# Reordering the end of attention: last subtractions, third and fourth value products, and the residual matmuls

**Trace summary.** One profiled execution on the slowest core, in us unless ns is written; L12 is line 12 of the kernel. 1 busy time (PEld: TensorE's weight loads), 2 busy tenths in 40 slices (PEclk: granted clock), 3 DMA queues, 4 the chain that ended last, 5 costly groups with the idle time before them and its releaser, 6 DMA issues.

```text
span 74.8 us, 1297 instructions; the slowest of 8 cores (73.2 to 74.8 us)
## 1 busy us (share of the span) xinstructions
PE 65.1 (87%) x467; PEld 50.1 (67%) x469; DVE 48.7 (65%) x124; ACT 46.1 (62%) x95; POOL 19.3 (26%) x27
## 2 busy tenths in 40 slices
PE   2923999999999999959999999999999999999720
PEld 0301446889679966937699869595746789977610
DVE  4915999999999958395896629562202306998240
ACT  3306999999999004598988866655722439890400
POOL 5900066666625631207097000000000000000020
PEclk9999999999999999999999999999999999999999
DMA  0598898100000000000000000000000000000004
GB/s 7 180 197 278 289 337 284 50 0 0 13 0 0 0 0 0 0 0 4 0 0 9 0 0 0 0 0 0 0 0 9 0 0 0 0 0 9 0 0 140
DMA packets 2022, 3.38 MB, mean 45 GB/s; under 512 B 352, under 2 KB 608, under 8 KB 2016
## 3 DMA queue, kind: packets, MB, share of 16 engines
q1 hardware_dynamic: 1872, 3.03, 13.7%
q10 hardware_dynamic: 144, 0.26, 1.1%
HBM read 3.03 MB, written 0.26 MB: 44 GB/s over the span
## 4 chain that ended last, share of the span: by engine, by line
issue 49%; DVE 22%; DMA 8%; ACT 8%; POOL 6%; POOLq 1%; PE 1%; DVEq 1%; SPq 0%
DMA wfc<-w_fc 8%; DVE prob L739 6%; DVE w_signed L747 3%; DVE ul L766 3%; POOL xn L977 2%; DVE x L797 2%; DVE prob L746 2%; POOL q_parts L974 2%; ACT q_st L638 2%; ACT q_parts L625 2%; ACT prob L567 2%; ACT k_st L632 1%; ACT prob L568 1%; POOLq L75 1%; DVE xl L754 1%
## 5 line engine op out<-in xcount | busy, mean ns | idle before, releaser
L934 POOL TENSOR_TENSOR w<-prob,w_signed 128x512 fp32r<-128x512 bf16 x8 | 9.9, 1239 | 12.1 <-DVE w_signed L747 12.1
L877 DVE TENSOR_REDUCE nmax<-ps 128x2 fp32r<-128x512 f32 x16 | 10.1, 684 | 2.4 <-PE ps L419 2.4
L643 ACT ACTIVATE prob<-ps 128x512 f32<-128x512 f32 x16 | 9.0, 596 | 2.9 <-PE ps L443 2.9
L939 POOL TENSOR_TENSOR gain<-ms,neg_half 128x2 f32<-128x2 f32 x2 | 1.4, 713 | 31.4 <-DVE ms L781 30.2
L277 PE MATMUL ps<-w,uh 128*128 128x256 f32 x32 | 8.7, 306 | 0.0
L265 PE MATMUL ps<-xh,w 128*128 128x256 f32 x32 | 7.9, 324 | 0.2 <-POOL w L934 0.2
L277 PE MATMUL ps<-w,ul 128*128 128x256 f32 x32 | 7.8, 278 | 0.0
L224 PE MATMUL ps<-filler 128*128 128x512 bf16 x16 | 6.4, 521 | 1.5 <-DVE filler L800 1.4
L766 DVE TENSOR_TENSOR ul<-u,uh 128x512 fp32r<-128x512 f32 x8 | 7.0, 887 | 0.4
L265 PE MATMUL ps<-xl,w 128*128 128x256 f32 x32 | 6.9, 289 | 0.1
L443 PE MATMUL ps<-ident_r,nmax 128*128 128x256 f32 x32 | 6.7, 292 | 0.1
(11 more groups left out here) (110 smaller groups left out, 136.6 us busy)
## 6 DMA issues: line engine op xcount, KB each, us to landing
wfc<-w_fc SPq DMA_DIRECT2D x4, 256.0 KB, 6.4
wproj<-w_proj SPq DMA_DIRECT2D x4, 256.0 KB, 8.0
wqkv<-w_qkv SPq DMA_DIRECT2D x1, 384.0 KB, 8.7
x<-hidden ACTq DMA_DIRECT2D x1, 256.0 KB, 5.7
wo<-w_o SPq DMA_DIRECT2D x1, 256.0 KB, 7.9
y<-x SPq DMA_DIRECT2D x2, 128.0 KB, 1.8
rope_sb<-rope SPq DMA_DIRECT2D x1, 16.0 KB, 8.1
```

What stands on the lines that cost most here:

```text
L643: e.activation(prob[:, :, w, :], halves(ps[:, ST_BANK[w % NST], :]), ACT.Exp, scale=HD ** -0.5).then_inc(a["exp_done"], 1)
L877: e.tensor_reduce(nmax[:, hp, t, :], halves(ps[:, MAX_BANK[m % NMAX], :]), AX.X, ALU.max, negate=True).then_inc(a["max_done"], 1)
L934: e.tensor_tensor(chunk_out(c), halves(w_mark[:, c, :]), halves(w_signed[:, c, :]), ALU.mult).then_inc(tern_done, 1)
```

**Old kernel.**

| | us |
|---|---|
| median of 3 runs | 77.56 (77.01 to 77.93) |
| the profiled execution, its time | 76.61 |
| its span (slowest core, core 0) | 74.8 |
| busy PE / DVE / ACT / POOL in the span | 65.1 / 48.7 / 46.1 / 19.3 |
| PE / DVE / ACT busy in 51.60 to 54.50 (2.90 us) | 2.81 / 0.50 / 1.36 |
| PE / DVE / ACT busy in 54.50 to 57.20 (2.70 us) | 2.70 / 0.50 / 0.38 |
| PE / DVE / ACT busy in 59.30 to 75.00 (15.70 us) | 11.87 / 8.43 / 7.02 |

**Computes.**

```python
x = x + 0.5 * ffn(layernorm(x))      # w1, w2 ternary; relu squared; rms norm
x = x + attn(layernorm(x))
x = x + 0.5 * ffn(layernorm(x))

# attn, 16 heads of 16, 4 key/value heads, S = 256
q, k, v = rope(x @ Wq), rope(x @ Wk), x @ Wv
p = softmax(q @ k.T / sqrt(16))      # per head
out = (p @ v) @ Wo
```

**Modification.** Only the order of work and one PSUM bank change; the same products are made. `subtract_max(15)` comes before `values(2)` on TensorE, and on ScalarE the exponentials of heads 14 and 15 come before `values_out(2)`. The fourth quarter uses bank 7 (a bank of the maxima scores) for its products and its turn, and the second pair of turned heads uses it too. `residual_turned` is split: one half stands before `values(3)`, one behind `turn_values(2)`. Both `project_turned(0, k)` now come ahead of `turn_heads(1)`, and `residual(1)` behind `project_turned(1, k)`.

```diff
--- before.py
+++ after.py
@@ -66,7 +66,7 @@
 WC_BANK = (5, 6)
 XT_BANK, KP_BANK, QP_BANK, RP_BANK = (0, 1), (2, 4), (6, 7), (5, 5)
 KT_BANK, QT_BANK = (0, 2), (1, 3, 5, 5)
-MAX_BANK, ST_BANK, O_BANK, X_BANK = (4, 0, 7), (6, 1, 3, 2), 5, 3
+MAX_BANK, ST_BANK, O_BANK, X_BANK = (4, 0, 7), (6, 1, 3, 2), (5, 5, 5, 7), 3
 XN_BANK = (0, 1)
 NMAX, NST = len(MAX_BANK), len(ST_BANK)
 
@@ -451,13 +451,15 @@
                 if v == 0:
                     e.wait_ge(a["va_done"], NT)
                     e.wait_ge(a["qst_done"], len(STACKS))
+                elif v == NQUART - 1:
+                    e.wait_ge(a["max_done"], HQ)
                 else:
                     e.wait_ge(a["ao_done"], v)
                 if v == 2:
                     e.wait_ge(a["at_done"], 1)
                 for tt in range(NT):
                     for n in range(HKV):
-                        mm = e.matmul(ps[QUAD * n:QUAD * n + QUAD, O_BANK, 0:S], va[:, tt, 2 * (v % 2) + n // 2, :],
+                        mm = e.matmul(ps[QUAD * n:QUAD * n + QUAD, O_BANK[v], 0:S], va[:, tt, 2 * (v % 2) + n // 2, :],
                                       prob[:, tt, HKV * v + n, :],
                                       start=tt == 0, stop=tt == 1, skip_group_check=True)
                 mm.then_inc(a["pv_done"], 1)
@@ -465,26 +467,24 @@
             def turn_values(v):
                 e.wait_ge(a["osb_done"], v + 1)
                 for t in range(NT):
-                    mm = e.transpose(ps[:, O_BANK, P * t:P * t + P], osb[:, v, P * t:P * t + P], ident[:])
+                    mm = e.transpose(ps[:, O_BANK[v], P * t:P * t + P], osb[:, v, P * t:P * t + P], ident[:])
                 mm.then_inc(a["oturn_done"], 1)
 
             def turn_heads(gp):
                 e.wait_ge(a["ao_done"], 2 * gp + 2)
                 for t in range(NT):
-                    mm = e.transpose(ps[:, O_BANK, P * t:P * t + P], ao[:, gp, t, :], ident[:])
+                    mm = e.transpose(ps[:, O_BANK[2 * gp + 1], P * t:P * t + P], ao[:, gp, t, :], ident[:])
                 mm.then_inc(a["aturn_done"], 1)
 
-            def residual_turned():
+            def residual_turned(k):
 
                 e.wait_ge(a["max_done"], HQ)
-                for k in range(KD):
-                    if k == 1:
-                        e.wait_ge(a["exp_done"], HQ - 2)
-                    if k == 0:
-                        e.wait_ge(a["xc_done"], NT)
-                    for t in range(NT):
-                        e.matmul(ps[:, XN_BANK[k], P * t:P * t + P], xn[:, t, P * k:P * k + P], ident[:],
-                                 start=t == 0, stop=False, skip_group_check=True)
+                e.wait_ge(a["xc_done"], NT)
+                if k == 1:
+                    e.wait_ge(a["exp_done"], HQ - 2)
+                for t in range(NT):
+                    e.matmul(ps[:, XN_BANK[k], P * t:P * t + P], xn[:, t, P * k:P * k + P], ident[:],
+                             start=t == 0, stop=False, skip_group_check=True)
 
             def project_turned(gp, k):
                 e.wait_ge(a["at_done"], gp + 1)
@@ -522,7 +522,7 @@
                         maxima_scores(w + NMAX)
                     subtract_max(w)
                     for v in range(NQUART):
-                        if w == HKV * v + 6:
+                        if w == HKV * v + 6 and v < 2:
                             values(v)
                         if w == HKV * v + 7 and v < 2:
                             turn_values(v)
@@ -530,17 +530,19 @@
                         turn_heads(0)
                 if hp in (1, 2):
                     stack_queries(1, hp - 1)
+            values(2)
+            residual_turned(0)
+            values(3)
             turn_values(2)
-            residual_turned()
-            values(3)
+            residual_turned(1)
+            turn_values(3)
             project_turned(0, 0)
-            turn_values(3)
             project_turned(0, 1)
+            turn_heads(1)
             residual(0)
-            turn_heads(1)
-            residual(1)
             for k in range(KD):
                 project_turned(1, k)
+            residual(1)
             project_out(0, 0)
             hidden_pair(1, 0)
             project_out(1, 0)
@@ -645,11 +647,11 @@
 
             def values_out(v):
                 e.wait_ge(a["pv_done"], v + 1)
-                e.activation(osb[:, v, :], ps[:, O_BANK, 0:S], ACT.Copy).then_inc(a["osb_done"], 1)
+                e.activation(osb[:, v, :], ps[:, O_BANK[v], 0:S], ACT.Copy).then_inc(a["osb_done"], 1)
 
             def heads_out(gp):
                 e.wait_ge(a["aturn_done"], gp + 1)
-                e.activation(at[:, gp, :], ps[:, O_BANK, 0:S], ACT.Copy).then_inc(a["at_done"], 1)
+                e.activation(at[:, gp, :], ps[:, O_BANK[2 * gp + 1], 0:S], ACT.Copy).then_inc(a["at_done"], 1)
 
             e.wait_ge(ln_sem[1]["rstd_done"], 1)
             scaled(KP_BANK, HKV * HD, KEYS, "kp_done", "ks_done")
@@ -678,10 +680,11 @@
                 if w in (3, 5):
                     stacked_queries(1, w // 2 - 1)
                 for v in range(NQUART - 1):
-                    if w == min(HKV * v + 6, HQ - 3):
-                        if v == 2:
-                            heads_out(0)
+                    if v < 2 and w == HKV * v + 6:
                         values_out(v)
+                if w == HQ - 3:
+                    heads_out(0)
+            values_out(2)
             values_out(3)
             heads_out(1)
 
@@ -881,7 +884,7 @@
 
                 gp, h = v // 2, v % 2
                 e.wait_ge(a["oturn_done"], v + 1)
-                o = ps[:, O_BANK, 0:S].rearrange("p (t j r) -> p t j r", t=NT, j=HKV)
+                o = ps[:, O_BANK[v], 0:S].rearrange("p (t j r) -> p t j r", t=NT, j=HKV)
                 e.reciprocal(rden[:, v, :, :], o[:, :, :, HD]).then_inc(a["rden_done"], 1)
                 e.wait_ge(a["rden_done"], v + 1)
                 e.tensor_tensor(ao[:, gp, :, HKV * HD * h:HKV * HD * (h + 1)].rearrange("p t (j d) -> p t j d", j=HKV),
```

**Effect.** Faster: a run takes 1.5% less time than it did.

| | before | after |
|---|---|---|
| median of 6 runs each, same chip, us | 77.44 (77.01 to 77.99) | 76.13 (75.70 to 76.69) |
| ratio after / before | | 0.9849, 95% interval 0.981 to 0.9888 |
| the profiled execution, us | 76.61 | 76.37 |
| its span (slowest core), us | 74.8 | 74.5 |
| spans of its eight cores, us | 73.2 to 74.8 | 72.3 to 74.5 |

The kernel is faster by 1.5%, with an interval from 0.9 to 1.5 us (0.0112 and 0.019 of 77.44). The spans of the two slowest cores lie only 0.3 us apart, because core 0 of the execution after came 0.77 us late to the changed stretch. That is a fair origin: in every profiled execution, before, after and of the experiments, they start 4.49 to 4.51 us behind the second value products, on all eight cores. A sign, as in +1.64 us, marks such a distance.

The account below looks back on a forecast made before the run. A chain between TensorE, ScalarE and VectorE, under TensorE's fixed order, was taken as the bound. The feed-forward block starting 1.0 to 1.1 us earlier gave 77.56 - 1.0 = 76.56; predicted 76.55 us, range 75.9 to 77.2.

Parts of the forecast that it names:

- What bounds the stretch: Last scores to second feed-forward block: no engine saturated; a TensorE, ScalarE, VectorE chain sets the time, TensorE's program order the waits.
- The exponentials: Last subtractions fit ahead of the third value products, still at 51.63 us; last two exponentials run about 51.5 to 52.6.
- The fourth products: Fourth value products start at 53.12 us, 1.34 us earlier, freed by their own bank of the third block's turn and divide.
- the first half of the residual: On TensorE between third and fourth value products, forecast to run from 52.63 to 53.12 us.
- What is given back: Behind the fourth products, third turn (0.27 us) and residual's second half (0.5 us); fourth turn near 54.89, 1.14 us earlier.
- The early projections: Both (about 0.85 us) stand between fourth turn and turn of the heads, ending just as it is ready, near 56.03.
- The second residual product behind the late projections: Moves into time in which TensorE waits for the split inputs; costs at most 0.1 us.
- The way to the other side: Early TensorE work only moves the wait, heads' turn 0.6 us later, clock lower longer in last block: 77.6 us; no own chance.

**Why the prediction was right in its time and its mechanism, and where a term was off.**

**The main cause.** Before the change, three things each held back the fourth value products at nearly the same moment: the last exponentials (an earliest start of about +2.5 us from the start of the third value products), the divide of the third quarter through the shared PSUM bank (about +2.7), and TensorE's own order with the third turn and eight residual passes ahead (+2.83). The first two are measured with the other constraints out of the way, as +2.54 and +2.72 us in the table; the exponentials (+1.41) and the divide (+2.28) stood at these places in the kernel before too. The change lifts all three, and the fourth products start at +1.64 us. Without the bank, or without the early exponentials, the gain at the turn of the heads shrinks from 1.09 us to 0.11 or 0.19; with parts of TensorE's new order put back it shrinks to 0.74 or 0.65:

| kernel | fourth products | turn of the heads | gained there | ratio to before |
|---|---|---|---|---|
| before | +2.83 | +5.54 | | 1 |
| before, with the fourth quarter's bank alone | +2.82 | +5.54 | 0.00 | 1.0014 |
| changed, but one bank for all quarters | +2.72 | +5.43 | 0.11 | 1.0007 |
| changed, but subtractions and exponentials late | +2.54 | +5.35 | 0.19 | 0.9978 |
| changed, but the copy ahead of the exponentials | +2.54 | +5.35 | 0.19 | none |
| changed, but the residual in one piece | +2.09 | +4.80 | 0.74 | 0.9884 |
| changed, but projections in the old order | +1.64 | +4.89 | 0.65 | 0.9856 |
| changed | +1.64 | +4.45 | 1.09 | 0.9849 |

So 77.44 us became 76.13 us (ratio 0.9849, 0.981 to 0.9888) because the early exponentials and the free bank together let the fourth value products start 1.19 us earlier in a chain that runs without slack to the end of the kernel: 1.08 us of it is still there at the turn of the row sums in the last block. The parts don't add: the change without its bank, or without its early exponentials, gains at most 0.2 us. The early exponentials and the bank with all of TensorE's old order behind them were not run. An estimate from rows: the copy of the third products starts at +1.13 us before and after (52.76 - 51.63, 53.53 - 52.40), and the third turn followed it by 0.44 us before; with 0.27 us for this turn and 0.99 us for the eight residual passes as before, the fourth products would stand at +2.83 again.

**What bounds the stretch: held.** The prediction named a chain between TensorE, ScalarE and VectorE and fixed program orders. The kernel before with only the new bank shows it: the buffer is free, and TensorE still makes the fourth products where its program has them, at +2.82 us. With the copy of the third products put back ahead of the last exponentials on ScalarE alone, ScalarE waited 1.28 us for that copy, though the last subtractions had ended at 52.34, 0.06 us behind the start of the third products. By the Trainium skill, page "PSUM — Partial Sum Buffer", section "Engine vs sequencer instructions", the queues of ScalarE and VectorE are strictly first in, first out, and matmuls start in program order. These traces agree: the 1.28 us were spent at the head of ScalarE's queue with a ready exponential behind it.

**The exponentials: held.** The last subtractions were to fit ahead of the third value products without moving them, and the exponentials to run from about 51.5 to 52.6 us beside them. The third products kept their 4.50 us from the second ones. Counted from the third products, the forecast for the exponentials is -0.1 to +1.0 us; they ran from 52.27 to 53.36 with the products at 52.40, -0.13 to +0.96.

**The fourth products: 0.15 us too early.** The prediction had them at +1.49 us from the start of the third value products, 1.34 us earlier than before; they came at +1.64, 1.19 us earlier. The term that was mis-sized is the first half of the residual, taken as 0.49 us, half of what the eight passes took before. Between the third and the fourth value products it takes 54.04 - 53.40 = 0.64 us, while the second half, between two turns, takes 55.77 - 55.32 = 0.45 us. All eight passes between the same two products take 54.11 - 53.02 = 1.09 us. So four passes cost 0.45 us each time and 0.19 us is paid once for standing between value products (0.64 - 0.45, and 1.09 - 2 x 0.45). Before, the eight passes had value products only behind them and took 0.99 us, 0.09 us above the price of the passes alone. Taking half of that left out most of the 0.19 us. Why a change between the 128 x 32 value products and the 128 x 128 passes costs this was not tested.

**What is given back: held.** The third turn (0.27 us forecast, 55.32 - 55.05 = 0.27 measured) and the residual's second half (0.5 forecast, 0.45 measured) stand ahead of the fourth turn, which was forecast 1.14 us earlier and is 1.03 us earlier. Of the 0.15 us lost at the fourth products 0.04 us comes back there, as the distance from the fourth products to their turn is 1.73 us where 1.77 was forecast: the residual's second half was set 0.05 us too high.

**The early projections: held, and they are as tight as said.** They take 56.85 - 55.98 = 0.87 us (0.85 forecast) and end just as the divide releases the turn of the heads: its weight load shows 0.16 us of waiting for VectorE. That turn is 1.09 us earlier, where 1.14 was forecast. The order counts, though: before, TensorE had 56.03 - 55.46 = 0.57 us between the fourth products and their turn, while ScalarE copied them, and one projection fitted in there; now that time is filled. With the projections in their old places in the changed kernel the fourth turn and the turn of the heads come 0.43 and 0.44 us later.

**The second residual product behind the late projections: held.** At most 0.1 us was allowed for it; the gain is 1.09 us ahead of it and 1.08 us at the turn of the row sums.

**The way to the other side did not happen.** The new order was to push the turn of the heads back by 0.6 us while the granted clock fell in the last block, for 77.6 us. The turn of the heads is not pushed back, and the clock was 1.00 from 50 to 72 us on core 0 after, the whole time in which TensorE still worked. The lower mean of the rest of the span belongs to its last 2.5 us, without matmuls; in the kernel before the clock was likewise 1.00 up to 72 us, so the 0.98 of its last stretch cost TensorE nothing.

**The time.** 76.55 us was forecast as 77.56 - 1.0, with 75.9 to 77.2 as the range; 76.13 us was measured. The traces' 1.08 us, taken from the 77.44 us that before measured in the comparison, give 76.36. The other 0.2 us lies within the interval of the ratio, and nothing in the traces shows a cause for it. So the traces bear out the forecast gain of 1.0 us, and why the measured one is 1.3 us stays open.

**What to carry to other kernels.**

When several constraints end within 0.3 us of each other, lifting the last of them gains at most the small step to the next one, and lifting an earlier one gains nothing, as with the bank alone here (0.00 us at the turn of the heads). So list for the waiting group when each of its inputs, its buffer and its place in program order come free, and lift them together. On an engine that runs in order, put work whose input is ready ahead of the copy that has to wait for another engine. When such a change fills an engine's wait, what lay there for free has to move: here the old order of the projections would have cost 0.44 us of a 1.09 us gain, by the distances in the trace.

**What the runs showed of the hardware.**

The changed stretch runs alike on all cores: in each of the profiled executions the turn of the heads follows the third value products by the same time on all eight cores, within 0.02 us. The spread of the cores' spans, 72.3 to 74.5 us after, arises ahead of it. The third value products start at 50.16 us on core 1 and at 52.40 us on core 0. The lag begins with the arrival of the input, in the list of DMA issues of core 0 first and of core 1 below it (line, kind, size, median us to landing):

```profile
x<-hidden ACTq DMA_DIRECT2D x1, 256.0 KB, 6.4
```

```profile
x<-hidden ACTq DMA_DIRECT2D x1, 256.0 KB, 3.5
```

VectorE starts its first statistics of the input at 7.15 us on core 0 and 4.33 us on core 1, and TensorE turns the normalised input from 9.76 and 7.41 us: a lag of 2.82, then 2.35, then 2.24 us at the third value products. A stretch of lower clock falls in the same part of core 0. In the busy times by stretch of core 0 and then core 1 (stretch, its length, busy time of PE, PEld, DVE, ACT and POOL, clock, DMA share, GB/s):

```profile
5.00:9.00 4.00, 1.35 (x4) 0.52 (x5) 1.78 (x7) 2.03 (x4) 0.00 (x0) 0.83 0.84 230
9.00:12.00 3.00, 3.00 (x14) 1.65 (x12) 2.90 (x8) 3.00 (x8) 1.16 (x1) 0.65 1.02 313
...
50.00:72.00 22.00, 20.81 (x185) 16.98 (x183) 10.92 (x29) 11.37 (x23) 0.72 (x1) 1.00 0.01 1
72.00:74.50 2.50, 0.00 (x0) 0.00 (x0) 0.27 (x1) 0.00 (x0) 0.00 (x0) 0.61 0.31 105
```

```profile
9.00:12.00 3.00, 3.00 (x15) 1.85 (x15) 2.48 (x8) 3.00 (x8) 1.16 (x1) 1.00 1.06 283
```

On core 0 the granted clock was at its lower level, 0.50 (1.2 of 2.4 GHz), in each microsecond from 8 to 11 us, and 1.00 again from 12 us. Its TensorE had made no matmul from 4.18 to 7.65 us, while on core 1, whose clock stayed at 1.00, it waited 0.56 us from 4.19 us and 0.38 us up to 7.01 us. The lag of core 0 was largest before that stretch and smaller after it, so the starts show nothing that the lower clock added; what the lag would have been at full clock was not measured. What follows for reading such profiles was shown: a gain of 1.08 us is exact to a few hundredths when counted from a point common to both traces, and nearly vanishes (0.3 us) in the spans of the two slowest cores.
